# Local attention of a decoder layer: both halves of the heads in one TensorE step, head by head in turn

### Which function is being tuned?

```python
def local_attention(q, k, v):            # q, k after l2norm, scales and rotary
    sim = jnp.einsum('bhwid,bhwjd->bhwij', bq, bk)      # contraction over 64
    sim = jnp.where(mask, -jnp.finfo(sim.dtype).max, sim)
    attn = jax.nn.softmax(sim, axis=-1)
    return jnp.einsum('bhwij,bhwjd->bhwid', attn, bv)

x = x + self_attention(layernorm(x))     # 16 heads of 16
x = x + cross_attention(layernorm(x), ctx)
h = layernorm(x)
for l in range(2):
    h = h + local_attention(...) @ wo[l]
    h = h + gated_mlp(layernorm(shift_token(h)))
x = x + h
```

### Which lines change?

The local scores of both quads are issued at the place of the second quad's step, and the first quad's step does nothing on TensorE. There both masks come first, and then the matmuls alternate between the quads: head 2t from partitions 0 to 63 into scores0, head 2t + 1 from partitions 64 to 127 into scores1. The semaphore for each quad is raised by its own last matmul. The local attends are likewise issued at the second quad's step, once the transposed probabilities of both quads have been read, and alternate between the output partitions 0 to 63 and 64 to 127. The orders of all other steps stay.

```diff
--- before.py
+++ after.py
@@ -367,14 +367,18 @@
             def local_scores(phase, m, j, i):
 
                 if j == 0:
-                    pe.wait_ge(m.s_qT_ready, 1 + KT + phase - CROSS)
-                    pe.wait_ge(m.s_kT_ready, KT + phase - CROSS)
-                add_mask(phase, m, i)
-                rows = slice(j * DH, (j + 1) * DH)
+                    return
+                pe.wait_ge(m.s_qT_ready, 1 + KT + phase - CROSS)
+                pe.wait_ge(m.s_kT_ready, KT + phase - CROSS)
+                for half in range(2):
+                    add_mask(phase, m, i - 1 + half)
                 for t in range(IT):
-                    last = pe.matmul(m.S[i % 2][:, t * P:(t + 1) * P], m.qTl[rows, t, :], m.kTl[rows, t, :],
-                                     start=False, stop=t == IT - 1)
-                last.then_inc(m.s_scores, 1)
+                    for half in range(2):
+                        rows = slice(half * DH, (half + 1) * DH)
+                        last = pe.matmul(m.S[half][:, t * P:(t + 1) * P], m.qTl[rows, t, :], m.kTl[rows, t, :],
+                                         start=False, stop=t == IT - 1)
+                        if t == IT - 1:
+                            last.then_inc(m.s_scores, 1)
 
             def transpose_probs(m, phase, j):
                 i = BEFORE[phase] + j
@@ -404,13 +408,15 @@
 
             def attend_local(phase, m, j, i):
                 if j == 0:
-                    pe.wait_ge(m.s_v_ready, 1 + phase)
+                    return
+                pe.wait_ge(m.s_v_ready, 1 + phase)
                 pe.wait_ge(m.s_pT_ready, i + 1)
                 for t in range(IT):
-                    h = 2 * t + j
-                    last = pe.matmul(m.O[j * DH:(j + 1) * DH, t * P:(t + 1) * P], m.Vl[:, h * DH:(h + 1) * DH],
-                                     m.pT[i % 2][:, t, :], start=True, stop=True)
-                last.then_inc(m.s_av_bank, 1)
+                    for half in range(2):
+                        h = 2 * t + half
+                        last = pe.matmul(m.O[half * DH:(half + 1) * DH, t * P:(t + 1) * P], m.Vl[:, h * DH:(h + 1) * DH],
+                                         m.pT[half][:, t, :], start=True, stop=True)
+                last.then_inc(m.s_av_bank, 2)
 
             def attend(m, phase, j):
                 (attend_pairs if phase <= CROSS else attend_local)(phase, m, j, BEFORE[phase] + j)
```

### Where does the old version spend its time?

The page is one execution under the profiler, slowest core; times in us unless marked ns, Lnnn a source line. Parts: engine busy times, 40 slices in busy tenths (PEclk is TensorE's granted clock), DMA queues, the critical chain, the costliest instruction groups (busy, mean ns, idle before and its releaser), DMA issues.

```text
span 185.8 us, 3244 instructions; the slowest of 8 cores (173.9 to 185.8 us)
## 1 busy us (share of the span) xinstructions
PE 161.6 (87%) x878; PEld 110.0 (59%) x878; DVE 92.5 (50%) x217; ACT 73.9 (40%) x274; POOL 65.8 (35%) x95
## 2 busy tenths in 40 slices
PE   6469992999979999887997979999989879899994
PEld 5269321368655445553563757897654457778972
DVE  3504451435663586636995423634585952247430
ACT  0032680633114497003328762532421959415410
POOL 1600009443030267414887141400446492334000
PEclk9957997558996699979999999999999999999999
DMA  3888799999400000000000000000000000000001
GB/s 70 255 245 131 134 280 322 335 313 332 153 10 0 0 2 5 0 0 0 0 0 0 4 0 2 4 2 0 0 0 4 0 0 2 0 0 4 2 4 56
DMA packets 6449, 12.39 MB, mean 67 GB/s; under 512 B 1740, under 2 KB 5024, under 8 KB 5920
## 3 DMA queue, kind: packets, MB, share of 16 engines
q1 hardware_dynamic: 6432, 12.19, 22.4%
HBM read 11.92 MB, written 0.26 MB: 66 GB/s over the span
## 4 chain that ended last, share of the span: by engine, by line
PE 55%; DVE 11%; issue 8%; SPq 7%; DMA 6%; POOL 6%; ACT 4%; DVEq 1%; ACTq 0%; POOLq 0%
PE scores L476 7%; PE transposes L424 7%; PE transposes L385 7%; DMA b<-in_b 6%; PE outputs L484 6%; PE scores L307 6%; PE scores L357 5%; PE outputs L401 4%; PE scores L375 3%; PE scores L300 2%; PE transposes L476 2%; POOL probs L812 2%; PE outputs L411 2%; DVE wide L637 2%; ACT probs L742 1%
## 5 line engine op out<-in xcount | busy, mean ns | idle before, releaser
L812 POOL TENSOR_TENSOR probs<-probs,rec 128x512 f32<-128x512 f32 x24 | 25.2, 1060 | 31.7 <-DVE rec L589 31.6
L742 ACT ACTIVATE probs<-scores,negmax 128x128 f32<-128x128 f32 x64 | 22.5, 394 | 17.2 <-PE transposes L385 11.8
L571 DVE TENSOR_REDUCE negmax<-scores 128x4 f32<-128x512 f32 x24 | 16.4, 688 | 18.6 <-PE scores L357 13.1
L385 PE MATMUL transposes<-ident,probs 128*128 128x128 f32 x96 | 16.8, 308 | 5.4 <-POOL probs L812 5.0
L357 PE MATMUL scores<-wide,qT 64*128 64x512 f32 x32 | 20.1, 817 | 0.4 <-DVE qT L562 0.2
L385 PEld LDWEIGHTS transposes<-ident,probs 128*128 128x128 f32 x96 | 11.7, 156 | 14.2 <-issue 13.8
L476 PE MATMUL scores<-hT,w 128*128 128x128 f32 x128 | 16.6, 277 | 0.7 <-DVE hid L680 0.7
L307 PE MATMUL scores<-w_qkv,xL 128*128 128x512 f32 x32 | 15.9, 631 | 0.9 <-ACT xL L710 0.9
L476 PEld LDWEIGHTS scores<-hT,w 128*128 128x128 f32 x128 | 15.5, 192 | 1.6 <-issue 1.5
L598 DVE COPY pT<-transposes 128x512 f32<-128x512 f32 x16 | 10.8, 686 | 8.8 <-PE transposes L385 8.6
L742 ACT ACTIVATE probs<-scores,negmax,rn 128x128 f32<-128x128 f32 x32 | 14.2, 461 | 2.0 <-DVE negmax L581 2.0
(11 more groups left out here) (105 smaller groups left out, 271.5 us busy)
## 6 DMA issues: line engine op xcount, KB each, us to landing
w_qkv<-in_w_qkv SPq DMA_DIRECT2D x2, 1536.0 KB, 18.4
w<-in_w SPq DMA_DIRECT2D x2, 1386.0 KB, 20.8
w<-in_w SPq DMA_DIRECT2D x2, 640.0 KB
wo_loc<-in_wo_loc SPq DMA_DIRECT2D x2, 512.0 KB, 18.4
w_cross<-in_w_cross SPq DMA_DIRECT2D x1, 768.0 KB, 6.3
w_self<-in_w_self SPq DMA_DIRECT2D x1, 512.0 KB, 5.2
X<-in_x SPq DMA_DIRECT2D x2, 128.0 KB, 2.1
w_self<-in_w_self SPq DMA_DIRECT2D x1, 256.0 KB, 5.2
```

What stands on the lines that cost most here:

```text
L385: last = pe.transpose(m.T[:, h * P:(h + 1) * P], m.probs[i % 2][:, h, :], ident[:])
L571: dve.tensor_reduce(m.negmax[i % 2][:], m.S[i % 2][:].rearrange("p (h c) -> p h c", h=QUAD), AX.X, ALU.max, negate=True).then_inc(m.s_negm ...
L742: last = act.activation(m.probs[i % 2][:, h, :], m.S[i % 2][:, h * P:(h + 1) * P], ACT.Exp, scale=scale, bias=m.negmax[i % 2][:, h:h + 1], ...
L812: pool.tensor_tensor(m.probs[i % 2][:], m.probs[i % 2][:], m.rec[i % 2][:].unsqueeze(2).broadcast_to([P, QUAD, P]), ALU.mult).then_inc(m.s ...
```

### How long did it take before?

| what | value |
|---|---|
| time, median of 3 (lowest, highest) | 183.94 us (183.80, 184.71) |
| profiled execution, span of its slowest core (2) | 185.8 us |
| spans of the 8 cores | 173.9 to 185.8 us |
| TensorE busy | 161.6 us, 87% |
| VectorE, ScalarE, GpSimd busy | 92.5, 73.9, 65.8 us |
| local scores L375 busy, 64 records | 9.2 us |
| local attends L411 busy, 64 records | 7.2 us |

### Did it help?

The edit cost 3.2% of the run time.

The change made the kernel slower. The ratio to the kernel before is 1.032, with a 95% interval from 1.020 to 1.044, which is 5.9 us on 183.94. The profiled execution took 191.47 us.

What follows compares the result with a forecast made beforehand. Bound taken: a chain hopping between TensorE and the softmax engines of two interleaved samples, in fixed order. Delays of 1.35 + 1.75 + 0.3 = 3.4 us on 183.94 gave 187.2 us, range 183.2 to 190.0.

Steps and rivals of the forecast that it cites:

- TensorE's gain by overlapping the array halves: In each local phase, sixteen alternating attends take about 1.0 us instead of 1.52, two score groups about 1.2 together.
- The delay in layer 0: ScalarE's read of sample 0's outputs starts 1.35 us later, behind sample 1's late exponentials; another place costs about 0.2.
- The delay in layer 1: Sample 0's maximum moves from 142.27 to 144.2, sample 1's key rotation starts 1.75 us later; another place costs about 0.1.
- The sum: Delays of both local layers added: 1.35 + 1.75 + 0.3 = 3.4 us on 183.94.
- The strongest way to the other side: Delays absorbed, shorter score and attend groups (6.4 us, halved in part) cut from the chain: 181.5 us; faster 0.16.

### Why the direction was right and the size was not

The main cause of the measured 3.2% is the place of the first half's scores (a half is one quad of heads). They are issued with the second half's, so that their softmax starts 1.9 to 2.0 us later in each layer, and what stands behind it in the queues starts later too: about 3.5 us in all. On top of it TensorE ran parts of both local layers at half its clock, which costs another 2 to 5 us depending on the core. The numbers below are of two stretches of TensorE's timeline: in layer 0 from the first local projection to sample 0's token shift (27.1 us before the change), and in layer 1 from sample 1's row transposes to sample 0's token shift (22.6 before). When the same alternating scores were issued at the first half's place, with everything else kept, one core was back at 27.1 and 22.7 us. With them at the late place the two stretches take 28.7 and 24.5 even when the clock stays up.

- **TensorE's gain by overlapping the array halves** was forecast as 1.0 us for sixteen attend records in turn and 1.2 for sixteen score records. They took 1.09 and 1.16. (The forecast's own rate, 0.57 us for eight records, gives 1.14 for sixteen and not 1.0.) Joined but half after half they took 1.58 and 1.71. The section "Part 3: Packing small matmuls — row/col tiling" of the Trainium skill's page "TensorE: Matmul & The Clock Gate" says that matmuls on different tiles of the array overlap. The trace agrees by these numbers.
- **The delay in layer 0** was forecast as 1.35 us, because ScalarE reads sample 0's outputs behind sample 1's late exponentials, plus 0.2 for sample 0's own scores. The stretch became 1.7 us longer on the cores that kept the full clock, and 1.5 us in the version with idle matmuls put into TensorE's waits. The total of 1.55 was about right, but with an error inside: sample 0's second transposes waited for GpSimd's normalisation, not for ScalarE's copy of the first ones, so that sample 1's exponentials began 2.0 us later rather than 1.65, and the read 1.5 us later rather than 1.35. And this read is only one of two places that hold the time. With the read moved ahead of those exponentials, TensorE's wait for it fell from 2.76 to 0.83 us, but the stretch only from 28.8 to 28.5, as VectorE's addition for sample 0 stands behind the reciprocal of the same softmax.
- **The delay in layer 1** was forecast as 1.75 us at the rotation of sample 1's keys and 0.1 later. Right in size: sample 0's maximum began 1.9 us later, the rotation behind it too, and the stretch was 1.9 us longer where idle matmuls kept the clock up. With the rotation moved ahead of that maximum it started 4.7 instead of 7.7 us into the stretch, but sample 0's exponentials then began at 10.1 instead of 9.0, and sample 1's normalised keys stand behind them in VectorE's queue. Whether this gains or loses at full clock is open, as no core kept it there.
- **The sum** of 3.4 us is close to the 3.5 measured at full clock. The step that failed is the one behind it: the forecast ended there, with no term for TensorE's clock, and so priced every matmul behind the new waits at the full one. In the profile after, all eight cores ran part of layer 1 at 1.2 GHz and five part of layer 0, where before only one core had such a time in these stretches. On one core TensorE had worked 2.60 of 6.80 us ahead of the fall, where it worked 5.06 before the change; sixteen score records then took 2.02 us instead of 1.16. From the first local projection to the last matmul the cores took 5.5 to 8.3 us more than before; about 3.5 of it is delay, and the remaining 2 to 5 is the clock. With idle matmuls in the waits, four of eight cores kept the clock and took 103.6 us for this, against 105.6 to 108.4. The section "What's actually happening" of the Trainium skill's page "TensorE: Matmul & The Clock Gate" says that activity is what releases the throttle. The trace agrees on these four cores; the other four still fell, for 3.4 us each, and took 105.1.
- **The strongest way to the other side**, the gain cut straight from the chain of waits, was 2.4 us. Only the attends had any: with them alone changed, the time from the first local projection to the last matmul fell by 0.85 us (ratio 0.987, 0.976 to 0.997). The shorter scores gave none even at the first half's place: together with the shorter attends they took 100.2 us at best, against 99.3 with the attends alone and 100.1 before. The Trainium skill's page "TensorEngine Tiling (Array Packing)" says under "PSUM Bottleneck" that tiling speeds up TensorE but not the reading of PSUM. The trace agrees: a local exponential, which reads the scores from PSUM, took 0.46 us before and after, and there are eight of them for each sample and layer.
- **The range** ended at 190.0 us, and the two executions behind the ratio took 189.77 and 191.47. It left no room for the clock, whose price alone was as large as the delay on some cores.

Open: which part of the half clock comes from the waits and which from TensorE's shorter work. In the profiles of the four versions with the first half's scores at the late place, every core fell in layer 1, for 6.8 to 13.7 us, also with half after half in place of turns. At the first place, where nothing was delayed, every core still fell, but most for 3.4 us only; there too the joined scores leave TensorE waiting longer (2.11 us ahead of the key transposes of layer 1, 0.61 before). Before the change no core fell in that stretch. No version restores TensorE's time in one of the two ways alone.

### What carries over to other kernels?

Two halves that are processed one behind the other form a pipeline: when they are joined for TensorE's sake, the joint step at the first half's place costs less than at the second's; see which serial work (here eight exponentials) waits for the first half. Try each joined step alone: here the attends gained 0.85 us and the scores lost. When a change opens a wait of 2 to 4 us on TensorE, look at how much TensorE works ahead of it and at the granted clock behind it: in this kernel the clock fell, and its price came on top of the delay and on some cores exceeded it. And where two samples share in-order queues, moving one step past a late neighbour may only show the next such neighbour.

### What did the hardware show that I had not expected?

- Adding 3.19 us of idle matmuls to a wait made layer 1 shorter on four of eight cores, as the clock stayed at 1.00 behind it: sixteen score records took 1.16 instead of 2.02 us.
- The same TensorE work can keep the clock on one core and lose it on another: ahead of the same point of layer 1 TensorE worked 4.90 of 6.80 us both on a core of the kernel before, which stayed at full clock, and on one core of the version with the attends alone changed, which then ran 10.2 us at half clock and lost 4.8.
- Half clock need not cost anything: with the scores at the first place one core ran 3.4 us of layer 1 at half clock and still took 22.7 us for the stretch, as TensorE was waiting for other engines there.
- Joining two score groups of 1.16 us each without any alternation already brought them to 1.71 together; alternation brought 1.16.
